# Packed attention averages, and a new order of drives, gating, key splits and bank copies

**Profiler page.** How to read it: one execution, slowest core, us unless ns; L and a number is a source line. 1 busy time by engine, 2 the same in 40 slices (tenths; PEclk the granted TensorE clock), 3 DMA queues, 4 the chain that set the end, 5 groups by cost and what they waited for, 6 DMA issues and landing times.

```text
span 781.1 us, 13600 instructions
## 1 busy us (share of the span) xinstructions
PE 657.2 (84%) x4531; PEld 478.5 (61%) x4531; DVE 585.5 (75%) x863; ACT 540.6 (69%) x1021; POOL 416.9 (53%) x362
## 2 busy tenths in 40 slices
PE   4899977889898797888888967789888788888986
PEld 2588946658676585676776757677673334344433
DVE  7435679998999999999999998983335545655542
ACT  3465475877969878688798897825637757766663
POOL 6400168898998999989999899930000000000000
PEclk8799999899999999999999998999999999989998
DMA  6323577577596886857868668720200000000000
GB/s 199 109 82 115 153 165 214 164 206 222 151 248 184 195 255 152 231 181 178 258 168 221 205 156 235 198 108 28 82 1 0 2 1 2 1 1 2 15 14 28
DMA packets 81412, 100.15 MB, mean 128 GB/s; under 512 B 32560, under 2 KB 37816, under 8 KB 81344
## 3 DMA queue, kind: packets, MB, share of 16 engines
q1 hardware_dynamic: 81344, 99.29, 45.2%
HBM read 96.12 MB, written 3.24 MB: 127 GB/s over the span
## 4 chain that ended last, share of the span: by engine, by line
PE 43%; DVE 18%; issue 18%; ACT 13%; POOL 7%; DMA 0%; DVEq 0%; POOLq 0%; ACTq 0%
DVE ps L1203 5%; PE ps L1818 5%; PE ps L1869 3%; DVE hc L1211 3%; DVE moe L1203 3%; POOL drive L682 3%; PE ps L1884 3%; POOL hc L690 3%; PE ps L1796 3%; PE ps L2114 3%; PE ps L1748 2%; PE ps L1844 2%; PE ps L2091 2%; PE ps L1728 2%; PE ps L2021 2%
## 5 line engine op out<-in xcount | busy, mean ns | idle before, releaser
L682 POOL TENSOR_TENSOR drive<-dtu,b_sb 128x512 f32<-128x512 f32 x160 | 203.1, 1278 | 0.5 <-PE ps L1818 0.4
L690 POOL TENSOR_TENSOR hc<-moe,c_sb 128x512 f32<-128x512 f32 x128 | 163.3, 1276 | 19.2 <-DVE moe L1203 18.9
L1203 DVE TENSOR_TENSOR_SCAN moe<-ps,drive 128x512 f32<-128x512 f32 x128 | 153.4, 1199 | 0.0
L1818 PE MATMUL ps<-ident,hc 128*128 128x128 f32 x1024 | 139.3, 284 | 0.6 <-POOL hc L690 0.6
L1818 PEld LDWEIGHTS ps<-ident,hc 128*128 128x128 f32 x1024 | 122.5, 147 | 25.8 <-issue 19.9
L1110 ACT ACTIVATE probs<-ps 128x1024 f32<-128x1024 f32 (+1 forms) x96 | 87.6, 915 | 62.6 <-PE ps L2091 50.8
L878 ACT ACTIVATE ps<-dt,negA 128x510 f32<-128x510 f32 x160 | 106.5, 677 | 29.2 <-DVE moe L1203 28.5
L1203 DVE TENSOR_TENSOR_SCAN ps<-decay_sb,ps 128x512 f32<-128x512 f32 x96 | 117.2, 1221 | 12.4 <-PE ps L1796 11.6
L695 POOL TENSOR_TENSOR stat<-stat,halfc 128x4 f32<-128x4 f32 x7 | 7.1, 1008 | 190.9 <-DVE stat L1472 190.9
L1211 DVE TENSOR_TENSOR hc<-ps,c_sb 128x512 f32<-128x512 f32 x128 | 85.3, 666 | 0.0
L878 ACT ACTIVATE decay_sb<-dt,negA 128x510 f32<-128x510 f32 x96 | 68.3, 711 | 16.3 <-DVE ps L1203 16.3
(11 more groups left out here) (281 smaller groups left out, 1224.3 us busy)
## 6 DMA issues: line engine op xcount, KB each, us to landing
b_sb<-bc_rows SPq DMA_DIRECT2D x128, 256.0 KB, 4.0
c_sb<-bc_rows SPq DMA_DIRECT2D x128, 256.0 KB, 4.0
xm<-spot_rows SPq DMA_DIRECT2D x48, 256.0 KB, 4.3
wbuf<-in_pack SPq DMA_DIRECT2D x16, 514.0 KB, 3.4
wbuf<-in_pack SPq DMA_DIRECT2D x8, 512.0 KB, 5.0
spot_rows<-c_sb SPq DMA_DIRECT2D x6, 256.0 KB, 4.5
x_sb<-in_x SPq DMA_DIRECT2D x4, 256.0 KB, 3.7
out<-x_sb SPq DMA_DIRECT2D x4, 256.0 KB, 2.3
```

The lines of the kernel that those rows point to most:

```text
L682: pool.tensor_tensor(drive_of(N, half), dtu[:, N // STATES % 2, half], b_sb[:, N % B_RING], ALU.mult) \
L690: pool.tensor_tensor(hc[:, 2 * (N % DEEP) + half], h_of(q), c_sb[:, N % C_RING], ALU.mult).then_inc(sem["hc_pooled"], 1)
L1203: dve.tensor_tensor_scan(h_of(q)[:, turn], decay_bank(q)[:, turn], source[:, turn], 0.0, ALU.mult, ALU.add).then_inc(sem["scan_done"], 1)
L1818: last = pe.matmul(ps[:, Y_BANK + half, block], hc[:, 2 * (N % DEEP) + half, block], ident[:], start=False, stop=True, is_transpose=True, ...
```

**Old kernel.**

| | before |
|---|---|
| median of 3 runs | 784.01 us (783.31 to 787.82) |
| the profiled execution | 782.85 us, its span 781.1 us |
| TensorE busy | 657.2 us, 84% of the span |
| VectorE busy | 585.5 us, 75% |
| ScalarE busy | 540.6 us, 69% |
| GpSimd busy | 416.9 us, 53% |
| scan stage, 250 to 350 us | VectorE 97.74, GpSimd 94.02, TensorE 85.01 of 100 us |
| 600 to 640 us | TensorE 32.73, ScalarE 25.01, VectorE 18.22 of 40 us |
| 640 to 700 us | TensorE 51.69, ScalarE 46.10, VectorE 35.63 of 60 us |
| 700 to 750 us | TensorE 44.46, ScalarE 31.78, VectorE 28.77 of 50 us |
| 750 to 781 us | TensorE 22.68, ScalarE 14.58, VectorE 9.42 of 31 us |

**Computes.**

```python
# layer 0, forward and backward in time: a state-space scan, 16 states a channel, 256 channels
h = exp(dt_t[..., None] * A) * h + (dt_t * u_t)[..., None] * B_t[:, None, :]
y_t = einsum('bdn,bn->bd', h, C_t)
...
y = (y + u * Dp) * silu(z)          # the gating
# layer 1, twice (causal with a latent, then a window of 32): 16 heads of 8, 4 key heads
scores = einsum('bhqd,bhkd->bhqk', q, k) / sqrt(8)
probs = softmax(where(mask, scores, -1e30))
out = einsum('bhqk,bhkd->bhqd', probs, v)
```

**Modification.** Five edits. (1) The averages of a key head's four query heads go into 32 rows as two pairs of 16, with the values shifted by 16 columns for the second pair, and both query halves share one bank; a sequence has one copy, one round of four transposes and one reciprocal in place of two each. (2) States 5 and 9 join `TURN_FIRST`, so that the drives of states 6 and 10 are turned ahead of the sum. (3) `gate_y` stands ahead of state 3's first scan, no longer behind it. (4) Keys are split ahead of queries, and the turn of the keys waits for the keys alone; the wait for turned queries stands behind the mask matmuls. (5) In the readers' order the events "T", "L" and "O1" come ahead of the slot's unit.

```diff
-TURN_FIRST = (4, 6, 8)
+TURN_FIRST = (4, 5, 6, 8, 9)
...
-        for n, at in ((2 * b, 4), (2 * b + 1, 8)):
-            put(6 * b + at + 2, "back", n)
-            put(6 * b + at, "copy", n)
+        put(6 * b + 10, "back", b)
+        put(6 * b + 8, "copy", b)
...
-        first = [ev for ev in here if ev[0] == "turn"]
+        first = [ev for ev in here if ev[0] in ("turn", "T", "L", "O1")]
...
-        v_ring = sb("v_ring", [P, 2, GT, KV, VW])
+        v_all = sb("v_all", [P, 2 * GT * KV * VW + VPAD])
+        v_ring = v_all[:, 0:2 * GT * KV * VW].rearrange("p (r t g d) -> p r t g d", r=2, t=GT, g=KV)
...
+                if N > STATES and N % STATES == LAG:
+                    gate_y(N // STATES - 1)
                 scan(N, 0)
                 turn_boundary(2 * N)
-                if N > STATES and N % STATES == LAG:
-                    gate_y(N // STATES - 1)
                 scan(N, 1)
...
                 elif kind == "split":
+                    dve.wait_ge(sem["qk_hi"], 2 * G + 1)
+                    dve.tensor_tensor(ks[:, r, :, 1::2], k_r.unsqueeze(2).broadcast_to([P, KH, 2, HD]), ks[:, r, :, 0::2],
+                                      ALU.subtract).then_inc(sem["qk_split"], 1)
                     dve.wait_ge(sem["qk_hi"], 2 * G + 2)
                     dve.tensor_tensor(qs[:, r, :, 2:4], q_r.unsqueeze(2).broadcast_to([P, QH, 2, HD]), qs[:, r, :, 0:2],
                                       ALU.subtract).then_inc(sem["qk_split"], 1)
-                    dve.tensor_tensor(ks[:, r, :, 1::2], k_r.unsqueeze(2).broadcast_to([P, KH, 2, HD]), ks[:, r, :, 0::2],
-                                      ALU.subtract).then_inc(sem["qk_split"], 1)
...
+            def head_out(b):
+                dve.wait_ge(sem["av_turned"], b + 1)
+                after(dve, "heads_done", 2 * b - 2)
+                dve.reciprocal(den[:, b % 2].rearrange("p (t i m) -> p t i m", t=2, i=2),
+                               ps[:, AV_BANK + b % 2].rearrange("p (t i m d) -> p t i m d", t=2, i=2, d=VPAD)[:, :, :, :, HD]) \
                     .then_inc(sem["den_done"], 1)
...
+                for t in range(2):
+                    o = ps[:, AV_BANK + b % 2, t * SEQ:(t + 1) * SEQ].rearrange("p (i m d) -> p m i d", i=2, d=VPAD)
+                    dve.tensor_tensor(heads[:, (2 * b + t) % TILES].rearrange("p (m i d) -> p m i d", i=2, d=HD),
...
-                pe.wait_ge(sem["qk_split"], 2 * G + 2)
+                pe.wait_ge(sem["qk_split"], 2 * G + (2 if part else 1))
...
-                if t % 3 < 2:
-                    after(pe, "heads_done", 2 * (b - 1) + qt + 1)
+                if t % 3 == 0:
+                    after(pe, "heads_done", 2 * (b - 1))
                 near = slice(P - WINDOW, P)
-                for kv in range(KV):
-                    g = slice(32 * kv, 32 * kv + 32)
-                    v = v_ring[:, b // 2 % 2, 2 * (b % 2) + kt, kv]
...
-                        last = pe.matmul(ps[g, AV_BANK + qt], v, probs[:, t % 3, kv], start=(t % 3 < 2), stop=(t % 3 != 1))
+                for pair in range(2):
+                    for kv in range(KV):
+                        g = slice(32 * kv, 32 * kv + 32)
+                        to = ps[g, AV_BANK + b % 2, qt * SEQ:(qt + 1) * SEQ]
+                        at = ((b // 2 % 2 * GT + 2 * (b % 2) + kt) * KV + kv) * VW + (0 if pair else VPAD)
+                        v = v_all[:, at:at + VW]
...
+                            last = pe.matmul(to, v, probs[:, t % 3, kv, pair * SEQ:(pair + 1) * SEQ],
+                                             start=(t % 3 < 2 and pair == 0), stop=(t % 3 != 1 and pair == 1))
...
-            def turn_back(n):
+            def turn_back(b):
-                pe.wait_ge(sem["av_copied"], n + 1)
-                for j in range(GROUP):
-                    last = pe.transpose(ps[:, AV_BANK + n % 2, j * P:(j + 1) * P], avT[:, n % 2, j * P:(j + 1) * P], ident[:])
+                pe.wait_ge(sem["av_copied"], b + 1)
+                for n in range(4):
+                    last = pe.transpose(ps[:, AV_BANK + b % 2, n * P:(n + 1) * P], avT[:, b % 2, n * P:(n + 1) * P], ident[:])
```

More of the change, by code:

```diff
@@ L43 @@
 VW = 32
+VPAD = 16
 CAP = SEQ // EXPERTS
@@ L269, in attention_timeline @@
             unit.append(("average", at // 2 - 1))
-        first = [ev for ev in here if ev[0] == "turn"]
+        first = [ev for ev in here if ev[0] in ("turn", "T", "L", "O1")]
         order += here + unit
-        readers += first + unit + [ev for ev in here if ev[0] != "turn"]
+        readers += first + unit + [ev for ev in here if ev not in first]
     return order, readers
@@ L475, in build @@
         kT = sb("kT", [P, 2, SEQ], F16)
-        v_ring = sb("v_ring", [P, 2, GT, KV, VW])
+        v_all = sb("v_all", [P, 2 * GT * KV * VW + VPAD])
+        v_ring = v_all[:, 0:2 * GT * KV * VW].rearrange("p (r t g d) -> p r t g d", r=2, t=GT, g=KV)
         avT = sb("avT", [P, 2, COLS])
-        den = sb("den", [P, 2, HEADS])
+        den = sb("den", [P, 2, 2 * HEADS])
         latT = sb("latT", [LAT, TOK])
@@ L774, in _ @@
             pool.tensor_tensor(stat[:, 3, rows], stat[:, 2, rows], halfc[:, rows], ALU.pow).then_inc(sem["ln_pow"], 1)
-            pool.memset(v_ring[:], 0.0).then_inc(sem["ones_ready"], 1)
+            pool.memset(v_all[:], 0.0).then_inc(sem["ones_ready"], 1)
             pool.wait_ge(sem["ones_ready"], 1)
-            pool.memset(v_ring[:, :, :, :, HD:HD + 1], 1.0).then_inc(sem["ones_ready"], 1)
+            pool.memset(v_ring[:, :, :, :, VPAD + HD:VPAD + HD + 1], 1.0).then_inc(sem["ones_ready"], 1)
             for ev in FILL[1:] + AT_READERS:
@@ L1045, in prepare @@
                         act.wait_ge(sem["turn_q"], TURN["turn", 2 * G - 3, 2] + 1)
+                    act.activation(ks[:, r, :, 0::2], qk[:, r, QH:].unsqueeze(2).broadcast_to([P, KH, 2, HD]), ACT.Copy) \
+                        .then_inc(sem["qk_hi"], 1)
                     act.activation(qs[:, r, :, 0:2], qk[:, r, 0:QH].unsqueeze(2).broadcast_to([P, QH, 2, HD]), ACT.Copy) \
-                        .then_inc(sem["qk_hi"], 1)
-                    act.activation(ks[:, r, :, 0::2], qk[:, r, QH:].unsqueeze(2).broadcast_to([P, KH, 2, HD]), ACT.Copy) \
                         .then_inc(sem["qk_hi"], 1)
@@ L1111, in exps, with copy_av @@
                                scale=HD ** -0.5).then_inc(sem["probs_ready"], 1)
[L1113 to L1117, removed]
+            def copy_av(b):
+                act.wait_ge(sem["av_done"], 3 * b + 3)
+                if b >= 2:
+                    act.wait_ge(sem["av_turned"], b - 1)
+                act.activation(avT[:, b % 2], ps[:, AV_BANK + b % 2], ACT.Copy).then_inc(sem["av_copied"], 1)
             for ev in AT_READERS:
@@ L1541, in prepare @@
                     after(dve, "av_done", 2 * len(BLOCKS) * (G - 1))
-                    dve.tensor_copy(v_ring[:, r, :, :, 0:HD],
+                    dve.tensor_copy(v_ring[:, r, :, :, VPAD:VPAD + HD],
                                     ps[:, PREP_BANK, 0:GT * 2 * KV * HD].rearrange("p (t c) -> p t c", t=GT)[:, :, KV * HD:]
@@ L1627, in _ @@
             dve.tensor_tensor(x_sb[:], x_sb[:], sq[:], ALU.add).then_inc(sem["x1_ready"], 1)
[L1629 to L1634, removed]
-                    .then_inc(sem["den_done"], 1)
[L1636 to L1640, removed]
+            def head_out(b):
[3 more added lines that the diff above has]
+                               ps[:, AV_BANK + b % 2].rearrange("p (t i m d) -> p t i m d", t=2, i=2, d=VPAD)[:, :, :, :, HD]) \
+                    .then_inc(sem["den_done"], 1)
+                dve.wait_ge(sem["den_done"], b + 1)
+                for t in range(2):
+                    o = ps[:, AV_BANK + b % 2, t * SEQ:(t + 1) * SEQ].rearrange("p (i m d) -> p m i d", i=2, d=VPAD)
+                    dve.tensor_tensor(heads[:, (2 * b + t) % TILES].rearrange("p (m i d) -> p m i d", i=2, d=HD),
+                                      o[:, :, :, 0:HD],
+                                      den[:, b % 2, t * HEADS:(t + 1) * HEADS].rearrange("p (i m) -> p m i", i=2).unsqueeze(3)
+                                      .broadcast_to([P, 2 * KV, 2, HD]), ALU.mult).then_inc(sem["heads_done"], 1)
             for ev in AT_READERS:
@@ L2070, in scores @@
                 corner = l and kt != qt
-                if t % 3 < 2:
-                    pe.wait_ge(sem["turn_copied"], TURN["turn", b, 1 + t % 3] + 1)
                 after(pe, "probs_ready", U - 1)
@@ L2084, in scores @@
                                       start=True, stop=False)
+                if t % 3 < 2:
+                    pe.wait_ge(sem["turn_copied"], TURN["turn", b, 1 + t % 3] + 1)
                 for kv in kvs:
@@ L2103, in average @@
                     pe.wait_ge(sem["v_ready"], b // 2 + 1)
-                if t % 3 < 2:
-                    after(pe, "heads_done", 2 * (b - 1) + qt + 1)
+                if t % 3 == 0:
+                    after(pe, "heads_done", 2 * (b - 1))
```

(13 more changed lines are left out.)

**Outcome.** Change in run time: -4.3%.

The kernel after takes 749.55 us, median of 4 runs (748.48 to 749.76); before it took 784.45 us in the same comparison. The ratio is 0.9567 with a 95% interval of 0.9531 to 0.9603: 4.3% faster, about 34 us (34.9 us between the medians). The profiled execution took 749.71 us, its span is 747.9 us.

What follows compares the result with a forecast made beforehand. TensorE in program order was taken to pace attention, VectorE the scans before it. Gains of 10.7 + 6 + 8 + 4 less 5 us gave about 24 us, so 760 us, with 746 to 777 us likely.

Steps and rivals of the forecast that it cites:

- 19.7 us for attention: Attention stage: turns back 10.7, heads' wait 6 and key wait 8 us gained, less 5 us for the averages.
- Half of the turns back go: Attention, TensorE: one bank holds both query halves, so matmuls turning back fall from 21.4 to 10.7 us, on the path.
- The wait for the heads vanishes: Attention, TensorE before an average: the 8.6 us wait mostly goes as banks are reused a sequence later, about 6 us.
- The key wait shrinks: Attention, TensorE: the 10.7 us wait for the key split shrinks by about 8 us; the queries may wait instead.
- Halved averages cost 5 us more, and at worst double: Attention: averages stay near 44.4 us plus 5; at worst 44.4 doubles, 799 us; slower by over 1% had chance 0.05.
- Scans, 4 us with the gating's move neutral: Scan stage: state 6, 0.72 us late, gains about 0.6 us in seven groups, 4 us; moving the gating changes nothing.

**Why the prediction was right in its total and wrong in several of its terms.**

The forecast was 760 us, from 746 to 777; measured were 749.55 us, about 34 us below before, where 24 were expected. Main cause: in attention TensorE works in program order and sets the pace, and the change took both matmul time (8.7 us) and waits (13.3 us less idle time) out of its stream, 22.0 us of 197.4; in the scans VectorE's waits for drives that TensorE forms fell from 11.6 to 1.4 us, and the stage by 11.2 us. The forecast had 19.7 us for attention and 4 for the scans. Point by point:

- **Half of the turns back go, 10.7 us.** The busy time of these transposes fell from 21.4 to 11.0 us, as forecast. What that alone is worth is not settled. With every transpose done twice in the kernel after, 6.5 us of matmuls came in and the attention stage grew by 2.1 us, but at a granted clock of 1.00 against 0.96, which the traces do not show to come from the transposes; in the kernel without the early bank copies the same doubling put in 7.9 us and the stage grew by 8.3 us.
- **The wait for the heads vanishes, 6 us.** This is TensorE's wait, before an average, for VectorE to have read the bank. Right, and larger: 8.6 us to none. With the packing alone undone the kernel was 16 to 18 us slower than with the full change, and this wait was back with 7.8 us.
- **The key wait shrinks, 8 us.** This term was too large. The wait of the keys' turn for their split fell from 10.7 us to none in the attention stage, but the edit alone brought 3 us: TensorE then came sooner to a bank copy of ScalarE's, and that wait grew from 1.3 to 7.8 us.
- **Halved averages cost 5 us more, and at worst double.** They cost nothing: 44.4 to 44.5 us, and the narrow corners 3.4 to 3.4. At the full clock the 16 matmuls of a block take 1.07 us, as its 8 did. The Trainium skill, TensorEngine Tiling (Array Packing), section Key Properties, says that different tiles can load weights and multiply in parallel. The trace agrees with that: the 16 matmuls, 397 ns each in the mean, lie within the 1.07 us.
- **Scans, 4 us with the gating's move neutral.** This step failed. It took one late state, 0.72 us, for the pattern. The trace has twelve waits of together 11.6 us, up to 1.7 us each: 6.3 us at state 6, and 5.3 us at states 5 and 10. In traces of two other kernels with the same scan code they came to 6.4 and 9.2 us, so the one trace that was read is also at the upper end. And the gating is not neutral: moved alone it brought about 10 us (ratio 0.9869) and removed every one of those waits. TensorE's sums of a new group wait for the gating; they began 0.2 us after state 3's scan in place of 2.45 us after it. The drives turned first brought about 9 us alone, and the two share the same waits.
- **The bank copies ahead of the exponentials were left out of the sum.** This was the largest miss. Undone alone, they cost 14 to 15 us: 763.08 against 749.55 us. Before, TensorE waited 4.8 us for the latent's copy and 1.3 us for the copies ahead of the output projection; with packing and early keys but late copies those waits were 4.8 and 10.8 us.

The edits do not add up. In attention packing alone took 7.5 us off and the keys alone 2.4 us, packing and keys together (with the scan edits) 8.0 us, and all three 22.0 us. The early copies thus brought 14.0 us beside packing and early keys; without packing, early keys and early copies (with the scan edits) gave an attention of 189.9 us against 195.0 with the keys alone, 5.1 us. Of the 14.0 us, 9.2 us are matmul time: without the early copies the same matmuls were busy 164.08 us at a granted clock of 0.91, against 154.87 us at 0.96. Most falls from 2.4 to 1.2 GHz lie at waits: seven of nine waits of 1.6 us without the early copies had one, and with them no wait was longer than 1.1 us and the clock fell three times. The Trainium skill, TensorE: Matmul & The Clock Gate, section What's actually happening, says that the throttled state is the default and that activity releases it. That most falls lie at waits agrees with this. Why the clock falls at one wait and not at its like stays open: before, with six waits of 1.6 to 1.7 us, it fell at three, and at five in the trace of a kernel with the same attention code. The three kernels with packing and late copies had 0.90 and 0.91 in attention, the seven others 0.93 to 1.00.

The forecast for attention, 19.7 us, came near the 22.0 us by luck: packing and early keys, for which it stood, brought 8.0 us without the early copies, and the copies, which it left out, the other 14.0. What early bank copies bring without packing and early keys was not run alone.

**What to carry to other kernels.**

Where one engine in program order sets the pace, shortening one wait only brings it sooner to the next; price the edits together, and follow each engine that feeds it to the next wait. Read the full list of waits for a line, not one instance: twelve waits at three states of the group came to 11.6 us, where one of them, taken for all groups, had given 4. And take a second trace before small differences are priced: the same attention code took 197.4, 199.6 and 200.9 us in three traces. When TensorE paces a stage, look at its granted clock in that stage beside its busy time, since the same matmuls took 6% longer at 0.91 than at 0.96.

**What the runs showed of the hardware that was not expected.**

Halving the columns and doubling the number of fp32 matmuls on four 32-column tiles left the time at 1.07 us a block, and the weight loads, now twice as many, did not show. Eight transposes in a row took 1.09 us where four took 0.66, so a test that doubles a row adds less than the row's time. The granted clock fell to its half level at waits of TensorE that were short: 1.6 us at most without the early bank copies, where attention had 0.91 in the mean, and some falls lay at waits of 1.0 to 1.1 us. The same instructions, up to 588 us, ran at the full clock in the trace with doubled transposes and fell to half at 578 us in that of the kernel after.
